# A recommendation tower on one core: SyncE's first four transfers in another order

### What is the reference?

```python
e = stack([tbl_f[ids[:, f]] for f in range(26)], axis=1)      # 512 x 26 x 128
T = concatenate([r_dense[:, None, :], e], axis=1)             # 512 x 27 x 128
Z = einsum('bnd,bmd->bnm', T, T)                              # all pairs of a sample
h = concatenate([Z[:, iu0, iu1], r_dense], axis=1)            # upper triangle, 351 + 128
h = maximum(h @ W_top1 + b_top1, 0)                           # 479 -> 512
h = maximum(h @ W_top2 + b_top2, 0)                           # 512 -> 256
y = h @ W_top3                                                # 256 -> 1
```

### What was edited?

The transfer of the first ids moves ahead of that of the gathers' indices, and the transfer of field 1's ids moves ahead of the two transfers of table 1. Nothing else differs: the same transfers of the same sizes by the same engine.

```diff
+            table_ids(0)
             sp.dma_start(idx[:], ids.rearrange("p (t f) -> p t f", t=TILES)).then_inc(idx_in, 16)
-            table_ids(0)
             for i in range(K_OH):
                 n = OH_CHUNKS[i]
+                if i == 1:
+                    table_ids(i)
                 if i >= TABLES:
                     sp.wait_ge(lo_ready, split_parts(i - TABLES, MOST))
...
                     sp.dma_start(table[:, i % TABLES, c0 * D:c1 * D],
                                  small[i][:, c0 * D:c1 * D]).then_inc(table_in[i] if part == 0 else tail_in[i], 16)
-                if i > 0:
+                if i > 1:
                     table_ids(i)
```

### Where does the old version spend its time?

How to read it: one execution, slowest core, us unless ns; L and a number is a source line. 1 busy time by engine, 2 the same in 40 slices (tenths; PEclk the granted TensorE clock), 3 DMA queues, 4 the chain that set the end, 5 groups by cost and what they waited for, 6 DMA issues and landing times.

```text
span 142.2 us, 2627 instructions
## 1 busy us (share of the span) xinstructions
PE 110.9 (78%) x981; PEld 90.7 (64%) x981; DVE 78.9 (56%) x202; ACT 78.3 (55%) x169; POOL 72.7 (51%) x68
## 2 busy tenths in 40 slices
PE   5978999999999999983432121179997999789594
PEld 5855878786878888862211111159895999689492
DVE  6689999999889999500000000056682358117532
ACT  3489999999999998420100000057792245617411
POOL 6788888888888888877777777200000000000400
PEclk9999999999999999998555555557999999999999
DMA  4999999988589210112222111100100000000000
GB/s 100 290 370 380 388 397 362 293 275 223 207 293 323 65 38 21 42 51 55 60 55 55 52 42 54 37 0 0 22 0 22 0 9 10 7 0 5 17 5 1
DMA packets 7413, 16.44 MB, mean 116 GB/s; under 512 B 2124, under 2 KB 3048, under 8 KB 7272
## 3 DMA queue, kind: packets, MB, share of 16 engines
q1 hardware_dynamic: 5290, 12.30, 25.2%
q0 software_dynamic: 1888, 3.71, 9.3%
q10 hardware_dynamic: 222, 0.26, 0.7%
HBM read 16.02 MB, written 0.00 MB: 113 GB/s over the span
## 4 chain that ended last, share of the span: by engine, by line
PE 53%; issue 20%; ACT 13%; another core or an unknown queue 4%; DVE 3%; DMA 3%; SPq 3%; POOL 0%; ACTq 0%; POOLq 0%; DVEq 0%
PE work L365 12%; PE work L398 11%; PE work L400 10%; PE work L355 7%; PE tp L384 3%; PE work L372 3%; ACT XT L547 3%; ACT hot L535 3%; ACT apart L525 3%; DMA Zt<-table 3%; SPq L273 2%; ACT t_hi L508 2%; DVE table L487 2%; PE work L349 2%
## 5 line engine op out<-in xcount | busy, mean ns | idle before, releaser
L338 POOL DMA_INDIRECT rows<-tbl,idx x56 | 68.9, 1230 | 17.9 <-issue 15.8
L398 PE MATMUL work<-hot,t_hi 128*128 128x512 f32 x108 | 43.7, 405 | 1.4 <-issue 1.2
L400 PE MATMUL work<-hot,t_lo 128*128 128x512 f32 x108 | 42.2, 391 | 0.0
L365 PE MATMUL work<-XT 128*58 128x52 f32 x512 | 23.4, 229 | 22.1 <-issue 21.5
L652 DVE TENSOR_SCALAR hot<-ids_bc,rownum 128x512 fp32r<-128x512 int32 x87 | 36.7, 484 | 2.2 <-PE work L400 1.6
L365 PEld LDWEIGHTS work<-XT 128*58 128x58 f32 x512 | 19.2, 142 | 27.4 <-issue 26.1
L487 DVE COPY table<-work 14x224 f32<-14x224 f32 x16 | 6.1, 381 | 42.3 <-remote 35.0
L398 PEld LDWEIGHTS work<-hot,t_hi 128*128 128x128 f32 x108 | 20.3, 188 | 9.0 <-issue 2.9
L487 ACT COPY table<-work 14x224 f32<-14x224 f32 x16 | 5.6, 351 | 34.4 <-remote 24.7
L273 POOL DMA_DIRECT2D Zt<-table x3 | 1.6, 535 | 42.0 <-DVE table L487 42.0
L400 PEld LDWEIGHTS work<-hot,t_lo 128*128 128x128 f32 x108 | 20.3, 188 | 3.5
(11 more groups left out here) (44 smaller groups left out, 58.6 us busy)
## 6 DMA issues: line engine op xcount, KB each, us to landing
table<-small SPq DMA_DIRECT2D x6, 640.0 KB, 6.1
ids_bc<-ids_oh SPq DMA_DIRECT2D x12, 256.0 KB, 5.0
table<-small SPq DMA_DIRECT2D x4, 512.0 KB, 9.0
w_sb<-w SPq DMA_DIRECT2D x1, 1024.0 KB
rows<-tbl,idx POOLq DMA_INDIRECT x56, 5.7
table<-small SPq DMA_DIRECT2D x2, 320.0 KB
w_sb<-w SPq DMA_DIRECT2D x1, 512.0 KB
dense_t<-dense SPq DMA_DIRECT2D x1, 256.0 KB
```

Of the source, the lines that this page charges most:

```text
L338: nc.gpsimd.indirect_dma_start(rows[:, t, place - FIRST, :], None, tbls[f], bass.IndirectOffsetOnAxis(ap=idx[:, t, place - FIRST:place - F ...
L365: last = nc.tensor.matmul(gr[PAD * s:PAD * s + COUPLED, half, q, 0:COUPLE * FIELDS], XT[:, b:b + COUPLE, :].rearrange("d s n -> d (s n)")[ ...
L398: nc.tensor.matmul(bank, t_hi[:, i % PARTS, c * D:(c + 1) * D], hot[:, k % HOTS, :], start=c == 0, stop=False)
L400: last = nc.tensor.matmul(bank, t_lo[:, i % PARTS, c * D:(c + 1) * D], hot[:, k % HOTS, :], start=False, stop=c == n - 1)
```

### How long did it take before?

| | us |
|---|---|
| median of three runs | 143.99 |
| lowest, highest | 142.34, 145.41 |
| the profiled execution | 143.99, its span 142.2 |
| TensorE, VectorE, ScalarE, GpSimd busy in the span | 110.9, 78.9, 78.3, 72.7 |
| largest share of the chain that ended last | PE 53%, issue 20%, ACT 13% |

### What was predicted before the run?

The prediction took the first 13 us as bounded by the order in which SyncE's transfers land, and summed 144.0 - 0.1 (second swap) + 0.4 (gathers' delay) = 144.3 us, range 142.8 to 145.8.

### Did it help?

Change in run time: +2.5%.

The kernel went from 143.89 us (median of 12, 142.34 to 146.8) to 146.91 us (median of 12, 145.97 to 149.95): slower, by a ratio of 1.0249 (95% interval 1.0207 to 1.0292). Ratios and their intervals leave out the executions that took over 1.5% more than the fastest of the same kernel; medians are of all.

What follows compares the result with a forecast made beforehand.

Steps and rivals of the forecast that it cites:

- The first ids, issued earlier, give nothing: Kernel start: ids issued at 0.74 instead of 1.22 us start VectorE and ScalarE about 0.4 us sooner, lost to TensorE's warm-up.
- The second swap gives 0 to 0.2 us: Second ids before table 1: ScalarE saves 0.41 us at 8.94 but waits for table 2 until 10.56; gain 0 to 0.2.
- The indices arrive 0.5 to 1.0 us later: Start of GpSimd's gathers: their indices go out 0.48 us later, behind 256 KB of ids, about 0.5 to 1.0 us in all.
- The gathers' row ends 0.5 to 0.9 us later: End of GpSimd's nearly back-to-back gathers, the last at 88.64 us: the row ends 0.5 to 0.9 us later.
- the halving: TensorE's half-clock crawl, about 64 to 93.66 us: half the gathers' delay, 0.4 us, was counted as reaching the end.
- a way to 147 us: Strongest slower case: crawl stretches with the gathers while table 1's late tail holds the second field; slower by over 2%: 0.03.

### Why was the prediction wrong?

The prediction was 144.3 us, within 142.8 to 145.8, with 0.94 on "within 2%". Measured were 146.91 us against 143.89, a ratio of 1.0249.

**The main cause.** The change lets the indices of GpSimd's gathers land about 2 us later (first gather at 5.86 instead of 3.93 us). GpSimd is then further behind when the lookups end at 61.4 us, and from there TensorE runs at a fraction of its rate (the slow stretch) until some 5 us after the last gather starts, while each outstanding gather adds 1.25 us. Holding back the gathers alone, until 7.02 us and with every transfer of SyncE as before, made the kernel 3.5% slower (149.01 us; interval 2.0 to 5.1%). Moving only the first ids ahead of the indices took 147.66 us (median of four, 145.71 to 148.99); moving only the second ids ahead of table 1 took 144.78 us, a ratio of 0.998 (0.990 to 1.005). Leaving out the last six of the 56 gathers took 137.33 us.

The profiled executions, one of each kernel, in us:

| kernel | first gather | last gather | slow stretch ends | clock at its higher level again | span |
|---|---|---|---|---|---|
| before | 3.93 | 88.64 | 93.66 | 97.5 | 142.2 |
| the change | 5.86 | 93.62 | 99.20 | 102.9 | 147.5 |
| first swap alone | 6.11 | 90.15 | 95.22 | 101.7 | 144.9 |
| second swap alone | 4.00 | 89.81 | 94.64 | 99.4 | 143.6 |
| gathers held back | 7.02 | 93.66 | 99.28 | 104.2 | 148.3 |
| six gathers fewer | 4.14 | 82.42 | 86.63 | 90.8 | 137.2 |

The order of the last gather, of the end of the slow stretch and of the span is the same in all six, and the slow stretch ends 4.2 to 5.6 us after the last gather starts. What follows the stretch isn't of one length: it took 48.3 to 50.6 us, with a mean granted clock from 0.96 down to 0.93.

Point by point:

- *The first ids, issued earlier, give nothing, as TensorE is in its warm-up until 6.19 us.* Right that nothing is gained, wrong in the reason. The ids landed only some 0.2 us earlier (4.5 us after their issue at 0.74, where the engines had waited for them until 5.48 before), and VectorE and ScalarE first waited for the head of table 0, on ScalarE's queue, which was cast at 5.41 instead of 3.88. VectorE's first one-hot tiles moved from 5.49 to 6.51 us. The first lookup came 1.0 us late, behind a warm-up that itself ran 5.38 instead of 4.70 us. That cost nothing: the lookups ended at 61.38 against 61.39 us.
- *The second swap gives 0 to 0.2 us, since table 2 lands when it did.* The result came out so, since the second swap alone made no difference that shows, but the reason did not hold in that run's trace. Table 2's cast began at 12.97 instead of 10.56 us and the lookups ended 2.4 us later; that hardly reached the end because the gathers held it. So this term was right in size by luck. In the trace of the whole change table 2's cast began at 10.25 us.
- *The indices arrive 0.5 to 1.0 us later.* Mis-sized by a factor of two to four: 1.93 us. I charged the 0.48 us of issue and at most 0.5 us for the 256 KB of ids ahead. Those 256 KB took far longer than their size at the 374 GB/s of a busy stretch says. At the start of the traffic the DMA view gives 163 GB/s from 2 to 3 us, shared with ScalarE's queue, with none of the 224-byte packets of the indices among them, where the kernel before had moved 86 packets under 512 bytes in the same microsecond.
- *The gathers' row ends 0.5 to 0.9 us later, and half of that, 0.4 us, reaches the end.* This is the step that broke the forecast. With the first swap alone the first gather started 2.2 us later, the last one 1.5 us and the end of the slow stretch 1.6 us; in the trace of the change it was 1.9, 5.0 and 5.5 us. So all of the last gather's delay reached the end of the stretch, and no run shows a half. By the medians the kernel took 3.0 us more for a start 1.93 us later. With the measured 1.93 us in the sum, the halving would still give 144.9 us, and no halving 145.8; the rest came by whole gathers or behind the slow stretch, as told below. That the stretch lasts as long as the gathers was named as a way to 147 us, but tied to a late tail of table 1 (its cast began at 9.16 us after the change, 9.58 before, so it wasn't late), and slower by over 2% was given 0.03. That this 147 lay so near the time measured is in part luck.

The view by microsecond that shows the third point, after:

```profile
DMA packets 89, 0.16 MB, mean 163 GB/s; under 512 B 0, under 2 KB 38, under 8 KB 89
...
q1 hardware_dynamic: 51, 0.10, 41.2%
q10 hardware_dynamic: 38, 0.06, 24.9%
```

and the same microsecond before:

```profile
DMA packets 193, 0.19 MB, mean 190 GB/s; under 512 B 86, under 2 KB 174, under 8 KB 193
...
q10 hardware_dynamic: 95, 0.14, 53.1%
q1 hardware_dynamic: 98, 0.05, 20.6%
```

The second row of each says how the queues share: q1 is SyncE's, q10 ScalarE's. With the small indices first, ScalarE's head moved 95 packets in this microsecond; with 2 KB packets of ids first, 38. The Trainium skill, "DMA: Bandwidth & Descriptors", section "Queues, rings and completion order", says that each DMA engine takes turns between queues by whole packets; the trace agrees, in that with large packets on one queue the other moved 0.4 of its packets in this microsecond.

**How the delay changed on its way.** During the lookups a gather takes 0.94 to 3.48 us, and from 60 us on, when VectorE has nothing more to do, every one takes 0.94 us. The gathers of 28 us, before, with VectorE's work around them:

```profile
28.04 1.89 POOL L338 DMA_INDIRECT rows<-tbl,idx  x1 [0.30 <-issue]
...
28.94 3.44 DVE L652 TENSOR_SCALAR hot<-ids_bc,rownum 128x512 fp32r<-128x512 int32 x8
...
30.24 1.28 POOL L338 DMA_INDIRECT rows<-tbl,idx  x1 [0.30 <-issue]
...
31.82 0.98 POOL L338 DMA_INDIRECT rows<-tbl,idx  x1 [0.30 <-PE work L400]
```

and after:

```profile
28.03 3.48 POOL L340 DMA_INDIRECT rows<-tbl,idx  x1 [0.30 <-issue]
...
28.92 3.45 DVE L654 TENSOR_SCALAR hot<-ids_bc,rownum 128x512 fp32r<-128x512 int32 x8
...
31.81 0.98 POOL L340 DMA_INDIRECT rows<-tbl,idx  x1 [0.30 <-PE work L402]
```

Both kernels start a gather at 28.0 and another at 31.8 us, against the same instructions of VectorE, but before two gathers were done in between and after one. Gathers end at instants that go with VectorE's schedule, so the delay changes by whole gathers. With the first gather at 5.86, 6.11 or 7.02 us (the change, the first swap alone, the gathers held back), the twelfth started at 26.44, 26.69 and 26.50 us; before, that was the fourteenth, at 26.46. From there the executions differ. By 61.2 us 34 had started before and 30 in this execution of the change, and the missing four cost 4 x 1.25 = 5.0 us (88.64 to 93.62). With the first swap alone one of the two was made up: before, the gather of 52.41 took 2.68 us, here that of 52.63 took 1.18.

The typical execution of the change (median 146.91 us) has no trace of its own. The nearest is that of the first swap alone (146.69 us): of its 2.7 us more of span, 1.6 came by the end of the slow stretch and 1.1 behind it, where the clock returned to its higher level 6.5 us after the stretch instead of 3.8. Why it returned later, no run tells.

The Trainium skill, "SBUF — State Buffer", section "Who interferes with whom", has VectorE and GpSimd share a port pair, which one of them holds for a whole instruction when VectorE runs in a mode with two ports; the 0.94 us beside an idle VectorE against up to 3.48 us beside a busy one agrees. No run here changed VectorE's instructions, and no trace shows their mode, so this link is argued from the traces and not tested.

**Left open.** What holds TensorE to one instruction in about 0.7 us during the slow stretch, and what keeps ScalarE and VectorE from their next instruction there (waits of 5.9 and 35 us that the profile puts down to "remote"), no run tells. Shown is only that the stretch shortens and lengthens with the gathers beside it. No run separates GpSimd's instructions from the transfers that they start, but the stretch outlasts both: before, the last gather's instruction ended at 89.58 us and the DMA engines moved nothing from 91.0 us on, while TensorE stayed slow until 93.66.

### What carries over to other kernels?

A small transfer that starts the longest chain of another engine goes ahead of the big ones, also where its engine looks unhurried: issued second, behind 256 KB, the 28 KB of indices landed 1.9 us later and the kernel took 3 us more. Where an engine is off the critical path for 60 us, count what it still has to do when the path meets it, in whole pieces of work (here 1.25 us each), rather than discounting its delay. A stretch in which no wait is named and an engine runs at a fraction of its rate is best tried by taking away the work beside it: six gathers fewer moved its end by 7.0 us and the median by 6.9.

### What did the runs show of the hardware that was not expected?

- With 256 KB of 2 KB packets ahead on SyncE's queue, the 192 KB on ScalarE's queue, issued at 0.74 us in both kernels, were ready for use at 5.41 us, and at 5.66 with the first swap alone; in the four kernels that issue the small indices first it was 3.88 to 4.47 us.
- The lookups absorbed a start 1.0 us later in full (61.38 against 61.39 us). Where they ended 2.4 us later, with the second swap alone, the first copy of pair products moved only by 1.0 us, as the gathers held it.
- Beside running gathers the pair-product matmuls came mostly one to four at a time, about 0.7 us or a multiple of it apart, at a granted clock of 0.50 (the lower of its two levels, 1.2 GHz); with the gathers over, 32 of them took 1.84 us (from 95.48 us, before) at the same clock.
- From the end of the slow stretch to the return of the granted clock to its higher level (2.4 GHz) it took 3.7 to 6.5 us, with TensorE busy nearly all the time.
- Gathers of 128 rows took 0.94 us of GpSimd with VectorE idle, and up to 3.48 us with VectorE busy.
